# Reordering the opening of the first cross-attention in an eight-core transformer kernel

**Trace summary.** The page is one execution under the profiler, slowest core; times in us unless marked ns, Lnnn a source line. Parts: engine busy times, 40 slices in busy tenths (PEclk is TensorE's granted clock), DMA queues, the critical chain, the costliest instruction groups (busy, mean ns, idle before and its releaser), DMA issues.

```text
span 307.2 us, 4830 instructions; the slowest of 8 cores (304.2 to 307.2 us)
## 1 busy us (share of the span) xinstructions
PE 269.8 (88%) x1908; PEld 214.7 (70%) x1908; DVE 175.8 (57%) x354; ACT 121.4 (40%) x206; POOL 61.0 (20%) x54
## 2 busy tenths in 40 slices
PE   7549999999999999897898879598988898979995
PEld 7536779999998746655565579597977677745552
DVE  4774899877642339552125487988873054473233
ACT  1147123446687537442314303254546222151110
POOL 0061569502242200000320000633330020000000
PEclk9798999999999999999999997999999999997999
DMA  6992579967004996037159699902210299000000
GB/s 144 269 351 109 119 170 325 235 194 225 1 14 170 282 303 235 2 138 209 66 163 274 218 235 322 364 28 103 58 47 0 97 258 364 4 2 0 2 0 10
DMA packets 8935, 46.90 MB, mean 153 GB/s; under 512 B 1488, under 2 KB 1744, under 8 KB 5840
## 3 DMA queue, kind: packets, MB, share of 16 engines
q1 hardware_dynamic: 8912, 46.59, 49.8%
HBM read 42.32 MB, written 0.07 MB: 138 GB/s over the span
## 4 chain that ended last, share of the span: by engine, by line
PE 66%; DVE 20%; issue 5%; DMA 4%; ACT 3%; SPq 1%; DVEq 0%; ACTq 0%
PE psA L1020 5%; DMA slot_a<-in_wk 4%; PE psB L598 4%; DVE workspace L1102 3%; PE psE L1470 3%; PE psA L1214 3%; PE psB L1214 3%; PE psA L74 3%; PE psE L83 3%; PE psA L1456 2%; PE psF L76 2%; PE psF L74 2%; PE psF L75 2%; PE psE L92 2%; PE psB L74 2%
## 5 line engine op out<-in xcount | busy, mean ns | idle before, releaser
L255 POOL TENSOR_TENSOR pl<-workspace,ph 128x1152 fp32r<-128x1152 f32 x6 | 15.9, 2656 | 53.6 <-ACT ph L249 53.6
L74 PE MATMUL psE<-ctx_hi,ph 128*128 128x258 f32 x68 | 20.0, 294 | 3.2 <-POOL pl L255 1.7
L74 PE MATMUL psF<-ctx_hi,ph 128*128 128x258 f32 x68 | 20.2, 296 | 0.0
L76 PE MATMUL psE<-ctx_hi,pl 128*128 128x258 f32 x68 | 19.2, 283 | 0.0
L76 PE MATMUL psF<-ctx_hi,pl 128*128 128x258 f32 x68 | 19.2, 283 | 0.0
L75 PE MATMUL psE<-ctx_lo,ph 128*128 128x258 f32 x68 | 19.2, 283 | 0.0
L75 PE MATMUL psF<-ctx_lo,ph 128*128 128x258 f32 x68 | 19.2, 282 | 0.0
L105 PE MATMUL psE<-ident 128*128 128x128 f32 x120 | 17.4, 311 | 1.5 <-POOL ident L370 1.5
L105 PEld LDWEIGHTS psE<-ident 128*128 128x128 f32 x120 | 16.9, 226 | 1.6 <-POOL ident L370 1.5
L242 ACT ACTIVATE turned<-turned 128x1024 f32<-128x1024 f32 x8 | 8.5, 1063 | 22.9 <-DVE turned L458 22.9
L1102 DVE TENSOR_REDUCE workspace<-workspace 128x128 f32<-128x1152 f32 x8 | 17.3, 2180 | 0.1
(11 more groups left out here) (418 smaller groups left out, 678.7 us busy)
## 6 DMA issues: line engine op xcount, KB each, us to landing
workspace<-workspace SPq DMA_DIRECT2D x32, 128.0 KB, 2.7
turned_e<-in_e SPq DMA_DIRECT2D x3, 768.0 KB, 10.1
probs_e<-in_e SPq DMA_DIRECT2D x3, 768.0 KB, 9.1
rows_e<-in_e SPq DMA_DIRECT2D x3, 768.0 KB, 13.8
slot_b<-in_f_w SPq DMA_DIRECT2D x2, 1024.0 KB, 8.5
probs_h<-in_f_h SPq DMA_DIRECT2D x2, 1024.0 KB, 8.5
rows_h<-in_f_h SPq DMA_DIRECT2D x2, 1024.0 KB, 13.7
weights_e<-in_e SPq DMA_DIRECT2D x2, 768.0 KB, 14.6
```

The lines of the kernel that those rows point to most:

```text
L74: pe.matmul(out, lh, rh, start=start, stop=False)
L76: return pe.matmul(out, ll, rh, start=False, stop=stop)
L255: engine.tensor_tensor(w.pl[e % 2][:, 0:w.tiles, :], pr, w.ph[e % 2][:, 0:w.tiles, :].bitcast(F32), ALU.subtract).then_inc(w.rested, 1)
```

**Old kernel.**

| | before |
|---|---|
| time, median of 3 runs | 308.51 us (308.33 to 309.14) |
| profiled execution: its own time | 308.96 us |
| profiled execution: span of the slowest core (core 0) | 307.2 us (all cores 304.2 to 307.2) |
| TensorE busy | 269.8 us, 88% of the span |
| VectorE, ScalarE, GpSimd busy | 57%, 40%, 20% |
| chain that ended last: TensorE, VectorE, DMA, ScalarE | 66%, 20%, 4%, 3% |
| granted TensorE clock, mean of core 0 | 0.978 |

**Task.**

```python
xn = layernorm(layernorm(x), g_lat, b_lat)          # 64 x 256
cn = layernorm(ctx, g_ctx, b_ctx)                   # 1024 x 256
q, k = xn @ Wq, cn @ Wk                             # 16 heads of 64
k = rope(k, cos, sin)                               # k * cos + swapped(k) * sin
p = softmax(q * 64 ** -0.5 @ k.T)                   # per head
out = (p @ (cn @ Wv)) @ Wo
```

**Patch.** The tables are fetched ahead of the key weights. ScalarE applies gain to the first two context rounds ahead of the key weights' first half, and splits the second half last. The low part of the key weights is made in quarters: the first by VectorE, the other three by GpSimd, once the whole context is split. TensorE makes the first halves of pairs 0 and 1, turns the normalised latents, makes the second halves, and then projects the queries. Pair 1's keys go to two other banks (psF, psC), and VectorE multiplies them by halves. VectorE normalises the latents and copies their turned form later. Fillers (keep_clock) are moved, and the 8 ahead of the scores are replaced by 6 behind the context's turns and 3 behind the projection.

```diff
@@ -319,9 +319,9 @@
 AHEAD0 = 3
 
 
-def keys0_banks(k, j):
-
-    return k.psB[:, :] if j == 1 else k.psA[:, :]
+def keys0_half(k, j, half):
+
+    return (k.psF, k.psC)[half][:, :] if j == 1 else k.psA[:, half * HALF:half * HALF + HALF]
 
 
 def round_bank(k, r):
@@ -340,8 +340,8 @@
     for part in range(2):
         tiles = slice(part * KT // 2, (part + 1) * KT // 2)
         sp.dma_start(k.raw[:, tiles, :], i.ctx.rearrange("(p k) d -> p k d", k=KT)[:, tiles, :]).then_inc(c.loaded[part], 16)
+    sp.dma_start(k.tables[:, :], i.tables).then_inc(k.tables_loaded, 16)
     k.stream.load(sp)
-    sp.dma_start(k.tables[:, :], i.tables).then_inc(k.tables_loaded, 16)
     sp.dma_start(c.cos, i.cos).then_inc(c.angles_loaded, 16)
     sp.dma_start(c.sin, i.sin).then_inc(c.angles_loaded, 16)
     k.stream.load(sp, 3)
@@ -363,17 +363,23 @@
     k.stream.load(sp, len(k.stream.order))
 
 
+def cross0_weights_lo(engine, k, u):
+
+    c, cols = k.c0, slice(2 * u * P, 2 * (u + 1) * P)
+    engine.tensor_tensor(c.wkl[:, :, cols], k.stream.at("wk0", KD)[:, :, cols], c.wkh[:, :, cols].bitcast(F32),
+                         ALU.subtract).then_inc(c.wk_lo, 1)
+
+
 def cross0_pool(pool, k):
     c = k.c0
     pool.memset(k.ident[:, :], 0.0).then_inc(k.zeroed, 1)
     pool.wait_ge(k.zeroed, 1)
     pool.affine_select(out=k.ident[:, :], in_=k.ident[:, :], compare_op=ALU.not_equal, fill=1.0, base=0, pattern=[[-1, P]],
                        channel_multiplier=1).then_inc(k.constants, 1)
-    for part in range(2):
-        cols = slice(part * HALF, part * HALF + HALF)
-        pool.wait_ge(c.wk_hi, part + 1)
-        pool.tensor_tensor(c.wkl[:, :, cols], k.stream.at("wk0", KD)[:, :, cols], c.wkh[:, :, cols].bitcast(F32),
-                           ALU.subtract).then_inc(c.wk_lo, 1)
+    pool.wait_ge(c.turned_lo, CTX0_ROUNDS)
+    for u in range(1, PAIRS // 2):
+        pool.wait_ge(c.wk_hi, 1 + u // 2)
+        cross0_weights_lo(pool, k, u)
     for u in range(KT):
         pool.wait_ge(c.rows_hi, u // 4 + 1)
         pool.tensor_tensor(k.lo[:, 1 + u, 0:D], k.raw[:, u, :], k.hi[:, 1 + u, 0:D].bitcast(F32), ALU.subtract).then_inc(c.rows_lo, 1)
@@ -428,15 +434,17 @@
 
     statistics(0)
     normed_rows(0)
-    v.wait_ge(k.rows0_loaded, 16)
-    norm_gained(v, chain, q.n, k.x[:, :], k.y[:, :], k.rows0[:, 0, :], k.rows0[:, 1, :])
     statistics(1)
     parts_of_round(0)
     normed_rows(1)
     parts_of_round(1)
-    norm_copy(v, q.n, k.psD, k.yT[:, :, :])
+    v.wait_ge(c.wk_hi, 1)
+    cross0_weights_lo(v, k, 0)
+    v.wait_ge(k.rows0_loaded, 16)
+    norm_gained(v, chain, q.n, k.x[:, :], k.y[:, :], k.rows0[:, 0, :], k.rows0[:, 1, :])
     parts_of_round(2)
     parts_of_round(3)
+    norm_copy(v, q.n, k.psD, k.yT[:, :, :])
 
     def multiply(j):
         v.wait_ge(c.keys, j + 1)
@@ -444,8 +452,14 @@
         if j == 0:
             v.wait_ge(c.angles_loaded, 32)
             v.wait_ge(c.signed, 1)
-        v.tensor_tensor(c.ks[j % 2], keys0_banks(k, j), c.sin, ALU.mult).then_inc(c.sined, 1)
-        v.tensor_tensor(c.kc[j % AHEAD0], keys0_banks(k, j), c.cos, ALU.mult).then_inc(c.multiplied, 1)
+        for to, by, done in ((c.ks[j % 2], c.sin, c.sined), (c.kc[j % AHEAD0], c.cos, c.multiplied)):
+            if j == 1:
+                for half in range(2):
+                    part = slice(half * HALF, half * HALF + HALF)
+                    last = v.tensor_tensor(to[:, part], keys0_half(k, j, half), by[:, part], ALU.mult)
+            else:
+                last = v.tensor_tensor(to, k.psA[:, :], by, ALU.mult)
+            last.then_inc(done, 1)
 
     def rope(j):
         v.wait_ge(c.swapped[j % 2], (j // 2 + 1) * 64)
@@ -458,8 +472,8 @@
         v.tensor_scalar(c.pr, k.psB[:, :].rearrange("p (t q) -> p t q", q=P), CLIP, -CLIP, ALU.min, ALU.max).then_inc(c.clipped, 1)
 
     multiply(0)
+    multiply(1)
     query_blocks(v, k, q)
-    multiply(1)
     rope(0)
     multiply(2)
     for j in range(PAIRS + 2):
@@ -502,14 +516,14 @@
         last.then_inc(c.gained, 1)
 
     deviations(0)
-    weights_hi(0)
-    weights_hi(1)
     a.wait_ge(k.tables_loaded, 16)
     gain(0)
     deviations(1)
     gain(1)
+    weights_hi(0)
     gain(2)
     gain(3)
+    weights_hi(1)
 
     a.wait_ge(c.angles_loaded, 32)
     for quad in (1, 3):
@@ -564,55 +578,56 @@
     c, q, w = k.c0, k.q0, k.c0.w
     pe.wait_ge(k.constants, 1)
     keep_clock(pe, k, k.psE, 24)
-    norm_turn(pe, k, q.n, k.y, k.psD)
     for r in range(CTX0_ROUNDS):
         for t in range(2):
             pe.wait_ge(c.normed, 2 * r + t + 1)
             for d in range(KD):
                 last = pe.transpose(round_bank(k, r)[:, d, t * P:(t + 1) * P], k.raw[:, 2 * r + t, d * P:(d + 1) * P], k.ident[:, :])
         last.then_inc(c.turned, 1)
-        if r == 0:
+        if r == 1:
             keep_clock(pe, k, k.psE, 10)
+        if r == CTX0_ROUNDS - 1:
+            keep_clock(pe, k, k.psE, 6)
 
     def keys(j, halves=range(2)):
         need(pe, c.multiplied, max(0, j - 1) if j < AHEAD0 else j)
+        if j == 1:
+            pe.wait_ge(c.gained, 3 + halves.start)
+        if j % 2 == 0:
+            pe.wait_ge(c.wk_lo, j // 2 + 1)
         cols = slice(j * P, (j + 1) * P)
         for half in halves:
             if j == 0:
                 pe.wait_ge(c.turned_lo, 2 * half + 2)
-                if half == 0:
-                    pe.wait_ge(c.wk_lo, 1)
             part = slice(P + half * HALF, P + half * HALF + HALF)
             for d in range(KD):
-                last = three(pe, keys0_banks(k, j)[:, half * HALF:half * HALF + HALF], (c.wkh[:, d, cols], c.wkl[:, d, cols]),
+                last = three(pe, keys0_half(k, j, half), (c.wkh[:, d, cols], c.wkl[:, d, cols]),
                              (k.hiT[:, d, part], k.loT[:, d, part]), d == 0, d == KD - 1)
         if halves.stop == 2:
             last.then_inc(c.keys, 1)
 
     def scores(j):
         pe.wait_ge(c.roped, j + 1)
-        if j == 0:
-            pe.wait_ge(c.multiplied, 2)
         need(pe, c.clipped, j)
         for t in range(KT):
             last = pe.matmul(k.psB[:, t * P:(t + 1) * P], c.kc[j % AHEAD0][:, t * P:(t + 1) * P], k.qd[:, j, :], start=True, stop=True)
         last.then_inc(c.scored, 1)
 
     keys(0, range(0, 1))
+    keys(1, range(0, 1))
+    norm_turn(pe, k, q.n, k.y, k.psD)
+    keys(0, range(1, 2))
+    keys(1, range(1, 2))
     query_project_tensor(pe, k, q, "wq0")
-    keys(0, range(1, 2))
-    keys(1)
+    keep_clock(pe, k, k.psB, 3)
     query_turn_tensor(pe, k, q)
     keys(2)
-    keep_clock(pe, k, k.psE, 8)
     pe.wait_ge(q.blocks, q.nth)
     k.stream.wait(pe, "wv0")
     wv = k.stream.at("wv0", KD)
     for j in range(PAIRS):
         scores(j)
         if j + AHEAD0 < PAIRS:
-            if j + AHEAD0 == PAIRS // 2:
-                pe.wait_ge(c.wk_lo, 2)
             keys(j + AHEAD0)
         if j == PAIRS - 1:
             weigh_sums(pe, k, w, j - 1)
@@ -1660,7 +1675,7 @@
     k.stream = Stream(sc, slots, [
         ("wk0", i.wk0, "a", None), ("wq0", i.wq0, "b", None), ("wv0", i.wv0, "c", None), ("wo0", i.wo0, "d", None),
         ("wk1", i.wk1, "e", None), ("a0_qk", i.a0_qk, "f", None), ("a0_vc", i.a0_vc, "g", None),
-        ("f0_w1", i.f0_w1, "a", (k.c0.wk_lo, 2)), ("f0_w2", i.f0_w2, "b", (k.q0.projected, 1)),
+        ("f0_w1", i.f0_w1, "a", (k.c0.wk_lo, 4)), ("f0_w2", i.f0_w2, "b", (k.q0.projected, 1)),
         (*h(0, 0, 0), "probs_h0", read0), (*h(0, 0, 1), "probs_h1", read0), (*h(0, 1, 0), "rows_h0", read0),
         (*h(0, 1, 1), "rows_h1", read0), (*h(1, 0, 0), "c", (k.c0.w.valued, PAIRS)), (*h(1, 0, 1), "d", (k.c0.fold.done, 1)),
         (*h(1, 1, 0), "g", (k.a0.fold.done, 2)), (*h(1, 1, 1), "a", (k.f0.upped, 2)), ("f0_w3", i.f0_w3, "b", (k.f0.upped, 2)),
```

**After the run.** New time over old: 0.9842, so faster.

| | before | after |
|---|---|---|
| time, median | 308.54 us (4 runs) | 304.11 us (303.66 to 304.28, 4 runs) |
| ratio to before, 95% interval | | 0.9842 (0.9825 to 0.9860) |
| slowest core of the profiled execution | 307.2 us (core 0) | 302.2 us (core 4) |
| mean span of the eight cores | 305.4 us | 301.0 us |
| first scores matmul, mean of the eight cores | 37.52 us | 32.53 us |

The kernel is faster by 1.58%, 4.9 us by the ratio. The first scores start 5.0 us earlier on the mean of the cores, the last pair's 4.7 us earlier, and the span ends 4.4 us earlier: what the opening gains, the loop and all behind it keep.

The account below looks back on a forecast made before the run. TensorE was taken to bound the loop over head pairs, after a multi-engine opening chain. First scores at 30.1 instead of 37.93 us gain 7.8, less 1 for swaps and clock: 301.6 us, 8 in 10 between 299.5 and 305.0.

Parts of the forecast that it names:

- VectorE's split took 2.71 us because GpSimd worked beside it: Opening: VectorE's split of the first context round takes 2.71 us beside GpSimd's weight split; the second took 0.69.
- The tables land near 11 us, and that makes room: Opening: tables land near 11 instead of about 14.7 us, so two rounds are gained and split while weights travel.
- The first keys start at 18.0 us: Opening: split at 16.6, VectorE's quarter by 17.3, fillers to about 18.0; first keys at 18.0 instead of 23.46 us.
- From the first keys to the first scores, 12.1 us: Opening: pair 0's keys ready at 22.6, then VectorE's multiplies 4.9, query blocks 1.4, rope addition 1.2; scores at 30.1 us.
- One microsecond off for swaps queued behind the weights, and for a slow clock: Deduction from the 7.8 us gain: 1 us for swaps behind weight loads and a slow clock at first keys.
- Nearly all of it reaches the end: Loop after the first scores: unchanged, weight loads released by its own progress, so nearly all of 7.8 us is kept.
- The forecast's other way: Opening and loop: GpSimd's later split and VectorE's queue stall pairs, clock stays 0.58, loop gives gain back: 310 us; slower 0.05.

Follow-up runs that it names:

- the three attempts: Against the changed kernel: rows0 behind key weights, weights held until context's first half landed (0.9947); also value/output weights behind swaps (1.0085); that, value weights waited for at first use (0.9962).

**Why the prediction was right in direction and too large in size.**

The main cause of the measured gain is that the context's first rounds no longer stand behind the key weights: on ScalarE, which split both halves of them first, and on VectorE, which was held up by GpSimd's subtractions for their low part. Before, the first key matmul followed the end of GpSimd's second subtraction by 3.2 us on three cores and by 4.25 us on five, whether the context had landed early or late; now it follows the landing of the context, by 10.66 us on seven cores. On the mean of the cores the first key matmul starts 3.6 us earlier (23.34 to 19.73 us), the first scores 5.0 us (37.52 to 32.53), and the slowest core's time falls by 4.9 us.

With ScalarE alone put back to splitting the weights first, the kernel takes 306.91 us, 3.1 us of the gain lost; on the three cores that end last, about a microsecond of the first keys' delay is six fillers, which there ran at a lowered clock (0.50 on one of them). With the weights' low part left to GpSimd without holding it back, it takes 306.05 us, 2.5 us lost; with only TensorE's order put back, the query projection between the halves of pair 0's keys, 305.57 us, 2.0 us lost. Together that is more than the gain. That these parts lie on one chain and overlap is an argument; no run put two of them back. Nor did a run put back the moved fillers alone: the higher clock of the first keys (0.58 to 1.00) is part of the gain behind them, with a share that is not separated. On core 4 the first six key products took 2.93 us before and 1.65 after.

- *VectorE's split took 2.71 us because GpSimd worked beside it.* Right, on the three cores where the split met it; on the other five it held up the second half's statistics, where an operation on 128x4 took 2.32 us instead of 0.16. The split takes 0.69 us in the changed kernel. With GpSimd's subtraction put beside VectorE again, the normalising of four tiles took 2.40 us instead of 1.38, the copy of a round 1.49 instead of 0.42 and the last split 1.66. The Trainium skill, GPSIMD Engine Reference, section 1 (Specifications), states that GpSimd's SBUF interfaces are shared with VectorE, and contended for by VectorE instructions in a 2-port mode or with two SBUF inputs; the traces agree that VectorE's SBUF-to-SBUF work runs long beside GpSimd's. GpSimd lost less: two quarters took 3.07 us beside VectorE's last split, 2.54 beside its normalising and copy, and three took 3.77 with neither beside them.
- *The tables land near 11 us, and that makes room.* The landing was right (about 11.1 us). Its worth is small: with the tables behind the key weights again the time was 304.92 us, about 0.8 us more and within the intervals, since on most cores the second round's gain, which stands behind the second half's statistics, starts near 16 us in any case.
- *The first keys start at 18.0 us: the second round is split at 16.6, VectorE's quarter of the weights' low part ends at 17.3, and fillers hold TensorE to 18.0.* This is the step that failed. On the profiled core the split ended at 19.4, the quarter at 20.0 and the fillers at 20.2. The sum has no term for the landing of the context; its times fit that of the one core whose rows it reads, 6.78 us. On five of the eight cores the landing had already been at 8.5 to 9.5, unseen since it held nothing up: the first keys came at 23.1 to 23.5 on all eight. In the changed kernel it is at 9.2 to 10.1 on six cores and the first keys follow it by 10.66 us, so they start at 20.1 on the slowest core and at 19.7 on the mean. The chain itself was sized well: 6.78 + 10.66 = 17.4, and the core with the landing at 6.87 starts at 17.52. With the 192 KB of row vectors moved out from ahead of the context and the weights held back until it had landed, it landed at 6.0 to 7.9 us and the first keys came at 16.7 to 18.5, on all cores 10.66 us behind; which of the two edits brought the landing forward was not tried.
- *From the first keys to the first scores, 12.1 us.* Nearly right: 12.5 us on the profiled core. Twelve half products of both pairs, then VectorE's multiplications, query blocks and rope addition one behind the other, set it as forecast, and the query projection hides behind them.
- *One microsecond off for swaps queued behind the weights, and for a slow clock.* Neither cost the slowest core anything. The clock was granted in full (1.00, the 2.4 GHz level) through the first keys on all cores; on one core the fillers ahead of them ran at 0.50 and held them up by 0.8 us. The swaps are waited for on the two cores with an early context alone, 0.8 and 1.7 us. Where the context was made to land early on all cores, seven of them waited, 0.9 to 3.9 us. The Trainium skill, DMA: Bandwidth & Descriptors, section on queues, rings and completion order, has each DMA engine consume the descriptors of a ring in order; swaps that wait behind weights issued earlier from the same queue agree with that, though no run tells waiting in order from sharing the bandwidth.
- *Nearly all of it reaches the end.* Right: 49.4 us from the first to the last pair's scores on the slowest core before, 49.6 after.

The forecast's other way, a clock that stays low through the keys and a loop that gives the gain back (310 us), did not come about.

The forecast time was 301.6 us (its own sum gives 301.7), measured were 304.11. First scores were forecast at 30.1 us and came at 32.58 on the profiled core; 2.1 us of the 2.5 us missing are the first keys' start. That both transfers out of the way bring the first scores to the forecast is shown: with the context relieved, the value and output weights issued later and waited for only at their first use, they started at 29.1 to 31.4 us, mean 30.2. That this would also end the kernel near 301 us is not shown: there VectorE waited 2.7 to 5.6 us on every core for the third pair's swaps, behind the moved weights, and the time was 3.7 us above the changed kernel's. Only single cores show where it could lead: one on which by chance nothing waited had its first scores at 29.72 us and its end at 297.4.

That the time came out only 2.5 us off is in part luck: the microsecond taken off was for swaps and clock, which cost the slowest core nothing, and it stood in for part of the wait that the sum left out.

**What to carry to other kernels.**

When a change takes the transfer away that a chain waits for, the next transfer down sets it; read its landing on every core before pricing the rest, since on the core at hand it may be early, and nothing shows where nobody waits. Where one queue carries everything, holding a load back for the sake of one wait can put it in front of another: in the three attempts here that cost 3.2, 3.7 and 7.5 us against the changed kernel. Work of GpSimd that is off the chain can still hold up VectorE operations between SBUF tiles that run beside it. Fillers that keep the clock up can themselves stand in the way once it has fallen, here by about a microsecond on single cores.

**What the runs showed of the hardware.**

- The same 512 KB of context, issued at about 2.0 us, landed between 6.9 and 10.1 us on the cores of one execution of the changed kernel, and between 6.7 and 9.7 in four more runs that leave the transfers up to the context as they are. Issued at 1.4 us, with the 192 KB from ahead of it and the weights out of its way, it landed between 5.9 and 8.3 in three runs.
- Beside GpSimd's subtraction, which reads two SBUF tiles, a VectorE operation on two SBUF inputs of 128x4 took 2.32 us instead of 0.16 and ended at 19.11 us, as GpSimd's instruction did (19.09). Statistics over one SBUF input (1.39 us for four tiles) and products of a PSUM bank with an SBUF tile (2.36 us for two) took no longer beside it than alone.
- After seven to nine microseconds without a TensorE matmul, in the run that waited for the value weights ahead of the first scores, the granted clock was 0.50 (the 1.2 GHz level, core 6, 38 to 42 us), and sixteen scores matmuls took 3.76 us instead of 2.02. On core 7 of the changed kernel, which idles 2.1 us ahead of the first scores, the granted clock is 0.77 and 0.81 in the two stretches of 4 us from 30 us on, and the last pair's scores come 50.7 us behind the first, against 49.6 on the others.
